# Gated cross-attention with a ternary feed-forward: accumulating DMAs for the context of four batches, and one more batch turned in blocks

### What does this kernel compute?

```python
def xattn(input1, input2):                       # input1 = layernorm(x), input2 = ctx
    theta_x = einsum('ld,bdt->btl', theta_w, input2) + theta_b
    phi_x = einsum('ld,bdt->blt', phi_w, input1) + phi_b[:, None]
    p = softmax(einsum('btl,bls->bts', theta_x, phi_x))
    g_x = einsum('ld,bdt->btl', g_w, input1) + g_b
    t_x = einsum('bts,bsl->blt', p, g_x)
    h = relu((t_x - mean(t_x)) * rsqrt(var(t_x) + eps) * ln_gamma + ln_beta)   # mean, var over l and t
    return einsum('ol,blt->bot', out_w, h) + out_b[None, :, None] + input2

def bitlinear(x, w):                             # rmsnorm, rows to 8-bit integers, weights to -1, 0, 1
    return einsum('bsi,oi->bso', activation_quant(rmsnorm(x)), weight_quant(w))

def ffn(x):
    return bitlinear(silu(bitlinear(x, w1)) * bitlinear(x, w2), w3)

x = x + tanh(g_xattn) * xattn(layernorm(x), ctx)
x = x + tanh(g_ffn) * ffn(layernorm(x))
```

### What does the change do?

The residual of batches 4 to 7 leaves VectorE: GpSimd issues for each a DMA that reads the scaled context from c_sb and adds it onto x in SBUF (`add_context`), and the loads of the context into c_sb, the last step's copy into it and `add_out` wait for that DMA. Batch 6 is now turned like batches 2 to 5: chunk 0 by TensorE, chunks 1 to 3 in blocks, which VectorE makes ahead of the row statistics in step 7; their `values` come after the last scores of that step. The last quarter of w3 is loaded after the fetch of batch 5's blocks. ScalarE's sums of w3 come later, and so do its total on TensorE, its scale on VectorE and its first rounds on GpSimd, which all move behind step 7's exponentials.

```diff
--- before.py
+++ after.py
@@ -153,7 +153,7 @@
 
         def first_block(i):
 
-            return 2 if i == 1 else 1 if 2 <= i <= B - 3 else TC
+            return 2 if i == 1 else 1 if 2 <= i <= B - 2 else TC
 
         def by_blocks(i):
 
@@ -221,6 +221,7 @@
             "up1_done", "up2_done", "sil_done", "hm_done", "sq_done", "hms_ready", "hr_ready", "qs_ready", "hq_ready",
             "dn_done", "xo_ready", "tail_a_ready", "tail_q_ready", "last_stored")]
         tail_q1_ready = sem("tail_q1_ready")
+        xd_made = {b: sem(f"xd_made{b}") for b in range(4, B)}
         blocks_ready, blocks_out, blocks_moved = sem("blocks_ready"), sem("blocks_out"), sem("blocks_moved")
         xT_loaded = [sem(f"xT_loaded{k}") for k in range(2)]
         hT_loaded = [[sem(f"hT_loaded{k}{h}") for h in range(2)] for k in range(2)]
@@ -242,8 +243,10 @@
                     .then_inc(x_loaded[b], 16)
 
             def load_c(b):
-                if b >= 2:
+                if 2 <= b < 6:
                     sp.wait_ge(xc_made, 2 * (b - 1))
+                elif b >= 2:
+                    sp.wait_ge(xd_made[b - 2], 16)
                 sp.dma_start(c_sb[:, b % 2], c_v[b]).then_inc(c_loaded[b % 2], 16)
 
             def load_weight(k, c):
@@ -310,10 +313,12 @@
             send_blocks(4)
             fetch_blocks(4)
             load_weight(2, 2)
-            load_weight(2, 3)
             load_c(7)
             send_blocks(5)
             fetch_blocks(5)
+            load_weight(2, 3)
+            send_blocks(6)
+            fetch_blocks(6)
 
             def turn_x(u):
                 sp.wait_ge(xq_ready, u + 1)
@@ -404,6 +409,13 @@
                     G.tensor_scalar(prob[:, i % 2, c], prob[:, i % 2, c], rsum[:, c:c + 1], 1.0, ALU.mult, ALU.mult)\
                         .then_inc(pnorm_ready, 1)
 
+            def add_context(b):
+
+                pool.wait_ge(xn_ready, 2 * b + 2)
+                pool.wait_ge(cb_made, 2 * b + 2)
+                pool.dma_start(x2[:, 2 * b * T:2 * (b + 1) * T].rearrange("p (h t) -> p h t", h=DH), c_sb[:, b % 2],
+                               accum_op=ALU.add).then_inc(xd_made[b], 16)
+
             def gated_context(i):
                 if i < 2:
                     pool.wait_ge(gates_ready, 1)
@@ -478,7 +490,8 @@
 
             def quant_h(t):
                 if t < 2:
-                    pool.wait_ge(pT_done, turn_no(B - 2 + t, TC))
+                    pool.wait_ge(pT_done, turn_no(B - 1 + t, 0))
+                    pool.wait_ge(blocks_ready, block_no(B - 2))
                 pool.wait_ge(qs_ready, t + 1)
                 h = h_sb[t % 2]
                 for half in range(2):
@@ -497,6 +510,8 @@
             for i in range(1, B):
                 normalise(i - 1, TC - 1 if i == 1 else TC)
                 gated_context(i)
+                if i >= 4:
+                    add_context(i)
                 if i + 1 < B:
                     x_root(i + 1)
                 if i == 7:
@@ -515,11 +530,10 @@
                     rounds((i - 2) // 2, 4 * (i % 2) + 2, 4 * (i % 2) + 4)
                 elif i == 7:
                     prep_root(1)
-                    rounds(2, 0, 2)
             normalise(B - 1, 2)
-            rounds(2, 2, 3)
+            rounds(2, 0, 2)
             tx_root(B - 2)
-            rounds(2, 3, 4)
+            rounds(2, 2, 4)
             prep_quant(1)
             rounds(2, 4, 6)
             tx_root(B - 1)
@@ -566,8 +580,8 @@
                 3: ((M, 1, 2), (M, 1, 4), (M, 1, 6)),
                 4: ((S, 0, 0), (S, 0, 2), (S, 0, 4)),
                 5: ((S, 0, 6), (M, 2, 0), (M, 2, 2)),
-                6: ((M, 2, 4), (S, 1, 0), (M, 2, 6)),
-                7: ((S, 1, 2), (S, 1, 4), (S, 1, 6)),
+                6: ((M, 2, 4), (S, 1, 0), (S, 1, 2)),
+                7: ((S, 1, 4), (M, 2, 6), (S, 1, 6)),
             }
 
             def slot(i, n):
@@ -593,6 +607,8 @@
 
             def p_copy(i, c):
                 act.wait_ge(pT_done, turn_no(i, c) + 1)
+                if (i, c) == (B - 1, 2):
+                    act.wait_ge(xd_made[B - 2], 16)
                 A.copy(turned_p(i, c), b_turn(i, c)[:, :]).then_inc(pT_ready, 1)
 
             def exp(i, c):
@@ -761,6 +777,7 @@
                         .then_inc(xn_ready, 1)
 
             def residual(b):
+
                 for o in range(DH):
                     if b >= 2:
                         dve.wait_ge(xn_ready, 2 * b + 2)
@@ -826,7 +843,10 @@
 
             def add_out(i, o):
                 dve.wait_ge(out_done, 2 * i + o + 1)
-                dve.wait_ge(xc_made, 2 * i + o + 1)
+                if i < 4:
+                    dve.wait_ge(xc_made, 2 * i + o + 1)
+                else:
+                    dve.wait_ge(xd_made[i], 16)
                 V.scalar_tensor_tensor(x_tile(2 * i + o), b_out(i, o)[:, :], tg[:, 0:1], x_tile(2 * i + o), ALU.mult, ALU.add)\
                     .then_inc(x2_ready, 1)
 
@@ -981,7 +1001,7 @@
                 row_max(2, 3)
 
             def later_step(i):
-                weight = {4: 1, 7: 2}.get(i)
+                weight = {4: 1}.get(i)
                 if i + 1 < B:
                     x_stats(i + 1, 0)
                     x_stats(i + 1, 1)
@@ -994,11 +1014,11 @@
                     prep_mean(0)
                 elif i == 6:
                     row_stats(1, 0)
-                elif i == 7:
+                for c in range(first_block(i - 1), TC):
+                    turn_blocks(i - 1, c)
+                if i == 7:
                     row_stats(1, 1)
                     prep_mean(1)
-                for c in range(first_block(i - 1), TC):
-                    turn_blocks(i - 1, c)
                 low_part(i, ph, b_ph, 1, ph_ready, phl_ready)
                 if weight is not None:
                     weight_scale(weight)
@@ -1013,13 +1033,16 @@
                 add_out(i - 3, 1)
                 row_max(i, 0)
                 tx_var(i - 2)
-                residual(i)
+                if i < 4:
+                    residual(i)
                 row_max(i, 1)
                 tx_norm(i - 2)
                 row_max(i, 2)
+                if i == 7:
+                    weight_part(2)
                 row_max(i, 3)
-                if i in (3, 6):
-                    weight_part({3: 1, 6: 2}[i])
+                if i == 3:
+                    weight_part(1)
 
             for o in range(DH):
                 x_stats(0, o)
@@ -1033,6 +1056,7 @@
                     later_step(i)
 
             sum_inverse(B - 1)
+            weight_scale(2)
             tx_mean(B - 2)
             add_out(B - 3, 0)
             tx_dev(B - 2)
@@ -1207,7 +1231,7 @@
             def out_proj(i, o):
                 if i == 0:
                     pe.wait_ge(*((pc_loaded, 16), (winv_ready, 1))[o])
-                if (i, o) in ((1, 1), (4, 1)):
+                if (i, o) in ((1, 1), (5, 1)):
                     pe.wait_ge(winv_ready, 2 if i == 1 else 3)
                 if i == B - 1 and o == 0:
                     pe.wait_ge(hm_done, 6)
@@ -1299,8 +1323,8 @@
             for i in range(B):
                 theta(i)
                 phi(i)
-                if i in (4, 7):
-                    weight_total({4: 1, 7: 2}[i], i)
+                if i == 4:
+                    weight_total(1, i)
                 if i >= 2:
                     for c in range(first_block(i - 2), TC):
                         values(i - 2, c)
@@ -1338,7 +1362,12 @@
                 scores(i, 3)
                 if whole:
                     values(i - 1, 3)
-
+                elif i == B - 1:
+                    values(i - 1, 1)
+                    values(i - 1, 2)
+                    values(i - 1, 3)
+
+            weight_total(2, B)
             out_proj(B - 3, 0)
             up(0, 0)
             out_proj(B - 3, 1)
```

### Where does the old version spend its time?

How to read it: one execution, slowest core, us unless ns; L and a number is a source line. 1 busy time by engine, 2 the same in 40 slices (tenths; PEclk the granted TensorE clock), 3 DMA queues, 4 the chain that set the end, 5 groups by cost and what they waited for, 6 DMA issues and landing times.

```text
span 295.2 us, 4357 instructions
## 1 busy us (share of the span) xinstructions
PE 288.6 (98%) x1294; PEld 153.6 (52%) x1294; DVE 241.4 (82%) x543; ACT 193.2 (65%) x315; POOL 197.8 (67%) x302
## 2 busy tenths in 40 slices
PE   7999999999999999999999999999999999999996
PEld 5766756575747475544444444444444444444444
DVE  3796988999998786999889887986986896867872
ACT  2387988898979888799755555465456456345720
POOL 3362597969692958657798776786786786665710
PEclk9999999999999999999999999999999999999999
DMA  7999597969696301010334274534344351651355
GB/s 253 416 418 407 216 345 248 271 223 309 235 315 252 82 3 35 1 37 2 71 76 92 59 134 107 55 89 107 72 97 84 74 129 48 124 125 20 90 104 180
DMA packets 56535, 44.32 MB, mean 150 GB/s; under 512 B 43456, under 2 KB 46656, under 8 KB 55488
## 3 DMA queue, kind: packets, MB, share of 16 engines
q1 hardware_dynamic: 56224, 43.79, 51.5%
q10 hardware_dynamic: 288, 0.27, 0.3%
HBM read 25.69 MB, written 7.86 MB: 114 GB/s over the span
## 4 chain that ended last, share of the span: by engine, by line
PE 76%; DVE 7%; DMA 5%; POOL 4%; issue 3%; ACT 3%; SPq 1%; DVEq 0%; POOLq 0%
PE bank L1259 37%; PE bank L1277 18%; PE bank L1203 6%; PE bank L1175 3%; PE bank L1220 3%; PE bank L1190 2%; PE bank L1152 2%; DMA placed<-spill 2%; DVE blocks L792 2%; PE bank L1139 2%; POOL stage L420 2%; DMA spill<-blocks 1%; DMA c_sb<-ctx_in_dram 1%; PE bank L1162 1%; PE bank L1290 1%
## 5 line engine op out<-in xcount | busy, mean ns | idle before, releaser
L1259 PE MATMUL bank<-wq,stage 128*128 128x512 bf16 x512 | 113.3, 379 | 0.0
L1259 PEld LDWEIGHTS bank<-wq,stage 128*128 128x128 bf16 x512 | 50.0, 98 | 61.6 <-issue 2.3
L892 DVE SCALAR_TENSOR_TENSOR stage<-bank,s,stage 128x512 f32<-128x512 f32 x64 | 47.6, 745 | 22.2 <-PE bank L1259 18.2
L634 ACT ACTIVATE xn<-stage 128x1024 f32<-128x1024 f32 x31 | 32.8, 1057 | 46.1 <-DVE stage L892 46.1
L626 ACT ACTIVATE stage<-bank,s 128x512 f32<-128x512 f32 x64 | 43.2, 680 | 16.4 <-PE bank L1259 14.4
L1277 PE MATMUL bank<-wq,prob 128*128 128x512 bf16 x224 | 50.5, 379 | 0.0
L486 POOL TENSOR_SCALAR stage<-stage,hsc 128x1024 f32<-128x1024 f32 x30 | 33.3, 1119 | 20.6 <-DVE hsc L923 20.6
L897 DVE TENSOR_REDUCE m<-stage 128x1 f32<-128x1024 f32 x31 | 37.7, 1216 | 0.8
L1277 PEld LDWEIGHTS bank<-wq,prob 128*128 128x128 bf16 x224 | 21.9, 98 | 26.5
L1175 PE MATMUL bank<-ph,th 128*128 128x512 f32 x96 | 31.1, 451 | 0.3 <-DVE ph L772 0.3
L492 POOL TENSOR_SCALAR prob<-stage 128x1024 bf16<-128x1024 f32 x30 | 30.8, 1043 | 0.0
(11 more groups left out here) (122 smaller groups left out, 454.6 us busy)
## 6 DMA issues: line engine op xcount, KB each, us to landing
stage<-w1t_dram SPq DMA_DIRECT2D x4, 1024.0 KB, 11.5
stage<-w2t_dram SPq DMA_DIRECT2D x4, 1024.0 KB, 8.9
stage<-w3t_dram SPq DMA_DIRECT2D x4, 1024.0 KB, 8.5
x<-x_dram SPq DMA_DIRECT2D x7, 512.0 KB, 6.3
c_sb<-ctx_in_dram SPq DMA_DIRECT2D x7, 512.0 KB, 7.5
out_dram<-stage SPq DMA_DIRECT2D x14, 256.0 KB, 2.4
spill<-blocks SPq DMA_DIRECT2D x4, 768.0 KB, 4.2
placed<-spill SPq DMA_DIRECT2D x16, 192.0 KB, 3.7
```

The costliest lines, as they stand in the source:

```text
L634: A.activation(junk, h_sb[t % 2][:, half * HF:(half + 1) * HF], ACT.Square, accum_out=ssq[:, half:half + 1]).then_inc(sq_done, 1)
L892: V.scalar_tensor_tensor(h_sb[k][:, c * 512:(c + 1) * 512], up_banks(n)[1][:, :], s12[:, u % 2, 1, k:k + 1], sil[n % 3], ALU.mult, ALU.mul ...
L1259: last = mm(bank[:, :], turned[:, row:row + P], wq[:, at:at + 512], start=q == 0, stop=q == KI - 1)
```

### What were the times without the change?

| quantity | value |
|---|---|
| time, median of 3 runs | 298.09 us (297.28 to 298.63) |
| time of the profiled execution | 296.97 us |
| span of its profile | 295.2 us |
| PE busy | 288.6 us (98%) |
| VectorE (DVE) busy | 241.4 us (82%) |
| ScalarE (ACT) busy | 193.2 us (65%) |
| GpSimd (POOL) busy | 197.8 us (67%) |
| last step's theta (batch 7) starts on PE | 96.32 us |
| granted TensorE clock | 0.999 of full speed |

### What was expected?

The prediction took TensorE to bound the kernel where the change acts; its terms, -1.3 - 0.35 + 1.3 + 0.7, gave about +0.3 us, a little off for relief elsewhere, so no change: 298.2 us, range 296.2 to 300.4 us.

### Faster or slower?

The edit cost 0.81% of the run time.

With the change the kernel took 299.59 us (median of 10 runs, 299.05 to 301.99) against 297.66 us before (10 runs, 296.96 to 298.63). The ratio is 1.0081, 95% interval 1.0062 to 1.0101: slower by 0.8%, which is 2.4 us of 297.66. The ratio is an estimate over the executions and not the quotient of the two medians, which differ by 1.9 us. The profiled execution took 300.93 us with a span of 299.1 us. It is one of the longer ones: the second half of its first context landed 1.1 us later than in the profile of before, and batch 4's theta starts 1.2 us later (54.65 after 53.43).

The account below looks back on a forecast made before the run.

Parts of the forecast that it names:

- forecast of no change: Whole kernel: time stays the same, 298.2 us; chance 0.47, against 0.25 for faster and 0.28 for slower.
- the sum: TensorE's terms in steps 6 and 7: -1.3 - 0.35 + 1.3 + 0.7, about +0.3 us, a little off for relief elsewhere.
- TensorE bounds the kernel: Where the change acts TensorE is busy for 98% of the span; some 2.2 us is the most to win.
- The 0.35 us gap before batch 4's blocks: Step 6: TensorE's gap should close, -0.35 us, as batch 4's residual of 1.20 us lay on its chain.
- the exception: Step 6: the gap before batch 4's blocks might not close if the new DMAs slow the blocks.
- three turns less: Batch 6: TensorE loses three turns of a chunk at 0.44 us, -1.3 us in all.
- a longer wait for the statistics: Step 7: three blocks on VectorE, 1.91 us, less 0.6 us given back, lengthen TensorE's wait by about 1.3 us.
- late blocks: Step 7: batch 6's blocks travel 10.7 us, landing near 113.5 us, wanted since about 112 us; counted as 0.7 us.
- Later rounds of w3: On GpSimd: the rounds moved later fall into its idle time and cost nothing.
- The strongest way to slower: Accumulating DMAs stretch the blocks' 10.7 us route by a few microseconds; TensorE waits in three steps, ending near 301 us.

### Why the range held and the forecast of no change did not

The main cause of the 0.8% is that both parts of the change put new waits ahead of TensorE, about 0.4% each: batch 6 in blocks, and the traffic of the four accumulating DMAs. With the DMAs alone, TensorE waited 1.06 us for batch 4's fetched blocks in step 6 instead of 0.35; with the blocks alone, 1.51 and 0.38 us for the statistics in step 7 instead of once 0.55. With the DMAs as changed and batch 6 turned by TensorE again the kernel was 0.41% slower than before; with the blocks in place and the DMAs made small (32 of 512 columns) 0.42%; with neither 0.09%, which is no difference; with both, as changed, 0.81%. The intervals of the two single removals (1.0014 to 1.0069 and 1.0015 to 1.0068) just reach that of the changed kernel (1.0062 to 1.0101); that of both removals (0.9981 to 1.0037) does not.

The blocks take three turns of 0.44 us from TensorE and put three transposes, 1.90 us together, with a wait of 1.36 us for GpSimd's normalisation ahead of them, into VectorE's queue of the last attention step, on whose statistics TensorE waits there. With the blocks, the residuals back on VectorE and no accumulating DMA, the kernel was 0.82% slower: there the DMAs' relief of VectorE and their traffic came out even.

With the blocks and small DMAs, what is left of the loss lies in the executions in which the granted clock fell, if the executions are parted by it afterwards. It fell in six of twelve executions, which had a median of 299.7 us; the six at full clock had 297.5 us, as the kernel before. In the changed kernel it fell in three of ten, and the seven at full clock still had a median of 299.28 us, so there the clock is the smaller part.

The prediction of 298.2 us, no change, within 296.2 to 300.4 us, held in its range: 299.59 us was measured, 0.8 us below the upper end. Its forecast of no change was missed: the sum was +0.3 us, measured were +2.4. That the time still lies in the range is owed to the range's width and not to the sum. Point by point:

- *TensorE bounds the kernel, so VectorE's savings count only as far as they close gaps.* True before the change. With batch 6 turned by TensorE, taking four residuals of 1.2 us off VectorE with next to no traffic moved the time by +0.09%, that is, not at all. With batch 6 in blocks the same relief took the loss from 0.82% (residuals on VectorE) to 0.42% (DMAs small). The waits in step 7 are the same in these two profiles (1.51 and 0.39 us, 1.51 and 0.38 us), so where the relief acts is not shown.
- *The 0.35 us gap before batch 4's blocks should close, unless the new DMAs slow the blocks.* This is the step that failed: the sum took the gap as closed, and gave the exception nothing. The accumulating DMA of batch 5 is issued 0.1 us after the store of batch 4's blocks; the store took 7.2 instead of 4.4 us and the gap grew to 1.83 us. With batch 5's DMA small the store still took 5.7 us, with all four small 4.2: a 1 MB load of w3 ahead of the store on SyncE's queue landed 4.2 us after the store was issued instead of 2.5, still 3.8 with batch 5's DMA small, and 2.3 with all four small. So the new DMAs slowed the blocks beside them and by what they put off ahead of them. Steps 4 to 6 took 1.9 us more in the profile, where 0.35 us less had been counted. The Trainium skill (DMA: Bandwidth & Descriptors, "Queues, rings and completion order") has each DMA engine take packets in turn from the queues that have work for it. By that, a second queue slows the first as soon as both have packets waiting; the trace agrees, with 4.4 us for the store without GpSimd's DMAs and 7.2 us with them.
- *Step 7: three turns less (-1.3 us), a longer wait for the statistics (+1.3), late blocks (+0.7).* The sum, +0.7 us, came out at 0.8 us in the profile of the changed kernel, but in part by luck. The waits for the statistics grew from 0.55 to 1.73 us (1.35 and 0.38), near the forecast, and that for the fetched blocks was 0.41 us; less the turns this gives +0.3 us, and what the other 0.5 us are is not shown. Also, this TensorE reaches step 7 1.9 us late. In the two profiles that reach it 1.3 and 2.4 us earlier than that, with no accumulating DMA and with all four small, the same step took 2.3 us more than before the change: the first product of batch 6 started 14.3 and 14.4 us after step 7's theta instead of 13.9, and the granted clock fell.
- *Later rounds of w3 cost nothing.* Borne out as far as the runs can tell: with the blocks and the traffic taken away and w3 as changed, the time was that of before, within 0.4%.
- *The strongest way to slower, DMAs that stretch the blocks' route, near 301 us.* It named a true mechanism, too large: TensorE waited for fetched blocks in two steps and not three, 1.83 and 0.41 us, and the other half of the loss came with batch 6's blocks.

The two parts add: 0.41% and 0.42% against 0.81%. What did not add are single waits of a profile. With only batch 5's DMA small, the largest wait shrank by 1.2 us and the time stayed. Without DMAs and with the residuals on VectorE, steps 4 to 6 were 1.3 us shorter than in the changed kernel and step 7 1.5 us longer, for the same time. Left open is how much of step 7's loss falls to each of its waits singly; moving one group of operations ahead of another there only moved the wait.

### What carries over to other kernels?

When two engines are nearly balanced, a saving on the fuller one that is paid for on the other has to be costed against the other's queue in that very step: 1.3 us less on TensorE cost 3.3 us of VectorE's queue and, with nothing taken off VectorE, lost 0.8%. A DMA that replaces engine work is not free either if it is issued beside transfers on which the next step depends; look at what the queues carry in the microseconds behind the issue. The longest wait in a profile is a cost only if nothing waits right behind it: take it away in an experiment before counting on it. And a profile is one execution: where its granted clock falls, see in how many of the others it does.

### What did the runs show of the hardware?

The granted TensorE clock can fall inside a kernel that is busy for 97% of its span, and in some executions of it only. Without accumulating DMAs it was 0.50 in a window of 2 us behind two waits of 1.51 and 0.39 us, and with small DMAs 0.52 and 0.63 in two such windows, near the lower of the two levels, 1.2 of 2.4 GHz; six score matmuls took 2.92 us there instead of 1.96. In the profile of the changed kernel, waits of 1.35, 0.38 and 0.41 us in the same step left it at 1.00, and so did waits of 1.50, 0.38 and 0.43 us with only batch 5's DMA small, so these waits alone do not decide it. With batch 6 in blocks 22 of 51 executions had a mean granted clock of 0.993 or 0.994; with batch 6 turned by TensorE it was 1 of 24.

A DMA of 512 KB that accumulates within SBUF took 7.6 us to land (median of four, beside other transfers) and held GpSimd for about 1.5 us at its issue, 0.56 us idle and 0.92 us busy. Cut to 32 KB it took 3.7 us to land. Batch 4's store of 768 KB took 3.3 to 4.4 us in the five kernels without such DMAs of 512 KB, and 5.2 to 7.2 us in the three with all four; batch 6's, with no load of weights ahead of it, took 3.3 us in the changed kernel with one issued 0.1 us behind it.
